# First retention stage: an addition ahead of each indirect transfer, one place for a group's eight scatters, and the keys' and queries' sums on VectorE

### Which function is being tuned?

```python
def _L0_tok_ref(token_ids, conv_w):        # a one-hot convolution of three taps: gathers of table rows
    for k in range(3):
        out = out + where(valid, table_k[ids shifted by k - 1], 0)
    return out

def _L0_attn_ref(X, Wq, Wk, Wv, gn_weight, gn_bias):   # 8 heads of 16
    q = xpos(X @ Wq)                        # x * cos + rot * sin
    k = group_norm(xpos(X @ Wk))            # over each head
    v = X @ Wv
    q = q * sigmoid(q)
    scores = einsum('bhsd,bhtd->bhst', q, k) * decay_matrix(S)
    return relu(einsum('bhst,bhtd->bhsd', scores, v) + X)

h = _L0_tok_ref(x, conv_w)
h = h + _L0_attn_ref(_layernorm(h), ...)
# the experts take _layernorm(h): each token goes to the 2 of 8 experts with the largest gate probability
gate_probs = softmax(x @ gate_w + gate_b); top_v, top_i = top_k(gate_probs, 2)
```

### What was edited?

GpSimd runs one addition on a spare piece of 128x128 f32 (part of `tv`, which is filled later) ahead of each gather and each scatter; each waits on the count of the one before. The eight scatters of a group stand together at the end of a step (group s-2), where before four stood there and four opened the next step. The sums of keys and of queries are VectorE's, straight after `k_rotate` and `place_tokens`, and after `find_index`.

```diff
             def gather(g):
                 p = g.par
-                pool.wait_ge(ids_ready, g.n + 1)
+                pool.wait_ge(ids_step, g.n * (GB + 1) + 1)
                 if g.is_past(2):
                     pool.wait_ge(h_ready, g.n - 1)
                 take_ids(g.after())
                 for b in range(GB):
+                    space_out(spare[:, 1, :], ids_step, g.n * (GB + 1) + (b + 2))
                     pool.indirect_dma_start(
...
             def scatter(g, parts):
-                if 0 in parts:
-                    pool.wait_ge(placed, g.n + 1)
-                    pool.sem_inc(pool_step)
                 for i in parts:
                     b, k = divmod(i, 2)
+                    if i == 0:
+                        pool.wait_ge(placed, g.n + 1)
+                    space_out(spare[:, 0, :], pool_step, g.n * (2 * GB) + (i + 2))
                     pool.indirect_dma_start(
...
-            def k_sum(g):
-                pool.wait_ge(krot_ready, g.n + 1)
-                if g.is_past(1):
-                    pool.wait_ge(kcen_ready, g.n)
-                pool.tensor_tensor(kx[:], kv[:, g.par, :, 0:D], kv[:, g.par, :, D:2 * D], ALU.add).then_inc(kx_ready, 1)
-
-            def q_sum(g):
-                pool.wait_ge(qrot_ready, g.n * 2 + 2)
-                if g.is_past(1):
-                    pool.wait_ge(q_ready, g.n)
-                pool.tensor_tensor(qx[:], qa[:], qb[:], ALU.add).then_inc(qx_ready, 1)
+            def space_out(x, step, n):
+
+                pool.wait_ge(step, n)
+                pool.tensor_tensor(x, x, x, ALU.add).then_inc(step, 1)
 
             def step(s):
-                if g := s.at(-3):
-                    scatter(g, range(GB, 2 * GB))
-                if g := s.at(1):
-                    q_sum(g)
                 if g := s.at(3):
                     gather(g)
-                if g := s.at(1):
-                    k_sum(g)
                 if g := s.at(-2):
-                    scatter(g, range(0, GB))
+                    scatter(g, range(2 * GB))
...
@@ VectorE
+            def k_sum(g):
+                dve.wait_ge(krot_ready, g.n + 1)
+                if g.is_past(1):
+                    dve.wait_ge(kcen_ready, g.n)
+                v.tensor_tensor(kx[:], kv[:, g.par, :, 0:D], kv[:, g.par, :, D:2 * D], ALU.add).then_inc(kx_ready, 1)
+
+            def q_sum(g):
+                dve.wait_ge(qrot_ready, g.n * 2 + 2)
+                if g.is_past(1):
+                    dve.wait_ge(q_ready, g.n)
+                v.tensor_tensor(qx[:], qa[:], qb[:], ALU.add).then_inc(qx_ready, 1)
...
                     find_index(g)
+                if g := s.at(1):
+                    q_sum(g)
                 if g := s.at(-1):
                     finish(g)
...
                     place_tokens(g)
+                if g := s.at(1):
+                    k_sum(g)
                 if g := s.at(0):
                     mask(g, 1, 0)
```

More of the change, by code:

```diff
@@ L122, in retention_phase @@
 def retention_phase(nc, h_all, w_all, routing, sent_d, ids_d, table_d, wq_d, wqs_d, wkkv_d,
-                    gn_w_d, gn_b_d, tabs_d, tabs_c_d, gate_w_d, gate_c_d, slot_c_d, tags_d):
+                    gn_w_d, gn_b_d, tabs_d, tabs_c_d, gate_w_d, gate_c_d, slot_c_d, tags_d, spare):
     with ExitStack() as ctx:
@@ L235, in retention_phase @@
         consts = sem("consts")
-        ids_ready = sem("ids_ready")
+        ids_step = sem("ids_step")
         tok_made = sem("tok_made")
@@ L321, in take_ids @@
                 pool.tensor_copy(cur_ids[:, g.par * GB:(g.par + 1) * GB],
-                                 ids[:, bass.ds(g.n * GB, GB)]).then_inc(ids_ready, 1)
+                                 ids[:, bass.ds(g.n * GB, GB)]).then_inc(ids_step, 1)
             def gather(g):
                 p = g.par
-                pool.wait_ge(ids_ready, g.n + 1)
+                pool.wait_ge(ids_step, g.n * (GB + 1) + 1)
                 if g.is_past(2):
@@ L347, in scatter @@
                         in_=xn_mid[:, g.par, b, :], in_offset=None).then_inc(scattered[g.par], 16)
-            def k_sum(g):
-                pool.wait_ge(krot_ready, g.n + 1)
-                if g.is_past(1):
-                    pool.wait_ge(kcen_ready, g.n)
-                pool.tensor_tensor(kx[:], kv[:, g.par, :, 0:D], kv[:, g.par, :, D:2 * D], ALU.add).then_inc(kx_ready, 1)
-            def q_sum(g):
-                pool.wait_ge(qrot_ready, g.n * 2 + 2)
-                if g.is_past(1):
-                    pool.wait_ge(q_ready, g.n)
-                pool.tensor_tensor(qx[:], qa[:], qb[:], ALU.add).then_inc(qx_ready, 1)
+            def space_out(x, step, n):
+                pool.wait_ge(step, n)
+                pool.tensor_tensor(x, x, x, ALU.add).then_inc(step, 1)
             def step(s):
-                if g := s.at(-3):
-                    scatter(g, range(GB, 2 * GB))
-                if g := s.at(1):
-                    q_sum(g)
                 if g := s.at(3):
                     gather(g)
-                if g := s.at(1):
-                    k_sum(g)
                 if g := s.at(-2):
-                    scatter(g, range(0, GB))
+                    scatter(g, range(2 * GB))
             pool.memset(ids[:, NB:], 0).then_inc(pool_step, 1)
+            pool.memset(spare, 0.0).then_inc(pool_step, 1)
             pool.wait_ge(ids_loaded, 16)
-            pool.wait_ge(pool_step, 1)
+            pool.wait_ge(pool_step, 2)
             take_ids(Group(0, 0, 0))
@@ L379, in _ @@
                 pool.wait_ge(scattered[i], (NG // 2) * (2 * GB) * 16)
+            pool.wait_ge(pool_step, NG * (2 * GB) + 2)
+            pool.wait_ge(ids_step, NG * (GB + 1) + 1)
         @block.tensor
@@ L2954, in build @@
                        routed.enter_context(nc.sbuf_tensor("ident_b", [P, P], F32)))
+            spare = tv[:, 0:2, :]
             retention_phase(nc, h_all, w_all, routing, sent, a["ids"].bitcast(U32), a["table"], a["wq"],
                             a["wqs"], a["wkkv"], a["gn_w"], a["gn_b"], a["tabs"], a["tabs_c"], a["gate_w"],
-                            a["gate_c"], a["slot_c"], a["tags"])
+                            a["gate_c"], a["slot_c"], a["tags"], spare)
             experts_phase(nc, routing, sent, done, a["pack"], a["fill_tags"])
```

### Where does the old version spend its time?

The page is one execution under the profiler, slowest core; times in us unless marked ns, Lnnn a source line. Parts: engine busy times, 40 slices in busy tenths (PEclk is TensorE's granted clock), DMA queues, the critical chain, the costliest instruction groups (busy, mean ns, idle before and its releaser), DMA issues. The chain is left out here.

```text
span 2258.1 us, 57460 instructions
## 1 busy us (share of the span) xinstructions
PE 2006.5 (89%) x19420; PEld 1513.2 (67%) x19420; DVE 1469.5 (65%) x4372; ACT 1340.2 (59%) x2844; POOL 1123.3 (50%) x1242
## 2 busy tenths in 40 slices
PE   4888878878878759999999968999999799999997
PEld 2555545555555547777777755777777589999997
DVE  3766666766767533333333337999999668888877
ACT  3655655555556322222222217999999589988985
POOL 4466566566555458887787862112112014333434
PEclk9998998989889769999999988999999899999999
DMA  2111111112111035555555641311110001111111
GB/s 80 55 54 54 58 55 55 55 54 60 51 53 47 29 105 167 166 163 163 161 160 158 164 136 49 132 41 37 46 37 28 6 25 39 44 39 39 39 48 39
DMA packets 113820, 168.88 MB, mean 75 GB/s; under 512 B 19235, under 2 KB 66748, under 8 KB 113573
## 3 DMA queue, kind: packets, MB, share of 16 engines
q1 hardware_dynamic: 87940, 105.22, 16.6%
q0 software_dynamic: 25760, 62.09, 8.6%
HBM read 121.92 MB, written 45.32 MB: 74 GB/s over the span
## 5 line engine op out<-in xcount | busy, mean ns | idle before, releaser
L344 POOL DMA_INDIRECT sent<-a_xn_mid,a_pos_cur x256 | 250.8, 980 | 94.1 <-issue 72.5
L1252 ACT ACTIVATE b_hT<-b_hbank,b_w 128x512 f32<-128x512 f32 (+1 forms) x156 | 98.3, 630 | 320.1 <-PE b_hbank L1222 267.3
L1196 POOL DMA_INDIRECT done<-b_y,b_row x270 | 264.2, 979 | 48.1 <-issue 43.7
L1232 PE MATMUL b_bank<-b_w,b_hT 128*128 128x128 f32 x2160 | 254.2, 275 | 0.9 <-DVE b_hT L1278 0.9
L1278 DVE TENSOR_SCALAR b_hT<-b_hbank,b_w 128x512 f32<-128x512 f32 (+1 forms) x156 | 105.7, 677 | 226.6 <-PE b_hbank L1222 206.4
L1232 PEld LDWEIGHTS b_bank<-b_w,b_hT 128*128 128x128 f32 x2160 | 247.5, 192 | 1.1 <-DVE b_hT L1278 1.1
L1222 PE MATMUL b_hbank<-b_xT,b_w 128*128 128x512 f32 (+1 forms) x624 | 247.2, 539 | 0.8 <-ACT b_xT L1259 0.8
L1485 POOL TENSOR_TENSOR c_k_early<-c_xn,c_k_decay 64x512 f32<-64x512 f32 x32 | 40.8, 1276 | 340.2 <-ACT c_xn L1692 340.2
L450 PE MATMUL a_bank<-a_wkkv,a_xT 128*128 128x384 f32 x256 | 122.4, 563 | 98.0 <-issue 86.3
L744 DVE TENSOR_TENSOR a_masked<-a_scores,a_tabs 128x1024 f32<-128x1024 f32 x128 | 154.7, 1220 | 45.9 <-remote 26.8
L1222 PEld LDWEIGHTS b_hbank<-b_xT,b_w 128*128 128x128 f32 x624 | 113.4, 192 | 87.5 <-issue 83.1
(11 more groups left out here) (245 smaller groups left out, 4728.9 us busy)
## 6 DMA issues: line engine op xcount, KB each, us to landing
b_w<-pack_dram SPq DMA_DIRECT2D x78, 258.0 KB
b_w<-pack_dram SPq DMA_DIRECT2D x78, 256.0 KB
c_rows<-done SPq DMA_DIRECT2D x32, 512.0 KB, 3.9
b_x<-sent SPq DMA_DIRECT2D x57, 260.0 KB
d_b_all<-b_rows SPq DMA_DIRECT2D x32, 256.0 KB, 3.4
out_dram<-h_all SPq DMA_DIRECT2D x32, 256.0 KB, 2.3
b_b<-pack_dram SPq DMA_DIRECT2D x78, 64.5 KB
tv<-tv_dram SPq DMA_DIRECT2D x1, 4736.0 KB, 16.0
```

The costliest lines, as they stand in the source:

```text
L344: pool.indirect_dma_start(out=sent_d, out_offset=bass.IndirectOffsetOnAxis(ap=pos_cur[:, g.par, b, k:k + 1], axis=0), in_=xn_mid[:, g.par, ...
L1196: pool.indirect_dma_start(out=done_d, out_offset=bass.IndirectOffsetOnAxis(ap=row[:, s.k, j:j + 1], axis=0), in_=y[:, s.par, j, :], in_off ...
L1232: m = nc.tensor.matmul(y_bank[s.par][:, j * D:(j + 1) * D], hT[:, c, j * P:(j + 1) * P], w[:, s.par, W2 + c * D:W2 + (c + 1) * D], start=( ...
```

### How fast was the old version?

| what | us |
|---|---|
| time, median of 3 runs (lowest, highest) | 2257.84 (2256.82, 2259.97) |
| the profiled execution: its own time, its span | 2260.11, 2258.1 |
| 300 to 500 us of the span: PE, DVE, ACT, POOL busy, of 200 us | 165.11, 138.09, 113.12, 118.88 |
| granted TensorE clock in that stretch, share of full speed | 0.90 |
| 800 to 1400 us (experts): PE, DVE, POOL busy, of 600 us; clock | 550.46, 221.36, 439.46; 0.94 |
| one sum of keys on POOL (L353), one of queries (L359), mean | 1.281, 1.263 |
| one gather's instruction on POOL (L332), mean | 0.981 |
| two starts of L842 in consecutive steps | 313.31, 337.91 |

### What happened to the run time?

Change in run time: -3.8%.

The changed kernel took 2171.31 us (median of 4 runs, 2167.65 to 2176.81) against 2257.33 us before (2256.67 to 2259.97): a ratio of 0.9619, with a 95% interval of 0.9597 to 0.9641, or 86 us less. The profiled span fell from 2258.1 to 2165.9 us. All of it lies in the first stage. Line 842 of before, now line 845, started last at 801.6 us and now does at 708.4 us; from there to the end were 1456.5 us and are 1457.5 us.

The account below looks back on a forecast made before the run. The prediction took a stall during GpSimd's bare run of scatters, with no engine full, to bound the step. Gaining 3 us less 0.3 for VectorE over 32 steps made 86 us: 2172 us, range 2120 to 2262.

Parts of the forecast that it names:

- The stall is tied to the bare run of transfers: First stage, VectorE before the gate's sum: additions end most of the idleness during eight back-to-back scatters, 3 of 4.2 us gained.
- The strongest way to the other side: First stage: stall stays, VectorE's 1.4 us and later scatters add about 0.5 us per step, 2274 us; chance of slower 0.16.
- GpSimd stays at 18 to 19 us of a step, off the path: First stage, GpSimd: twelve transfers with additions of 0.35 us cost about 18 us, and 2.5 us of sums leave.
- TensorE's 20 us a step is the floor: First stage: TensorE needs about 20 us of each 24.6 us step, so the step can fall no lower.
- The sums cost VectorE 1.4 us a step: First stage: VectorE takes two sums of about 0.69 us, busy for 17 of 24.6 us; some 0.3 us counted as loss.
- The sum: 32 steps shorter by 2.7 us each: First stage: 3 us of stall gained less some 0.3 for VectorE, over 32 steps 86 us, so 2172 us.

### Why was the prediction right in its sum and wrong on what limits it?

The main cause is this: while GpSimd issues its eight scatters 1.28 us apart, TensorE's semaphore updates arrive late from about the fourth on, the gate's by 3.60 us in the median, and what waits for TensorE stands still. The additions put the transfers 1.59 us apart, and the same updates are late by 0.01 us. Taking the additions out of the changed kernel, and nothing else, moved it from 2171.31 to 2345.44 us. With the two sums left on GpSimd, which the additions then fill, the additions gave 37 of the 86 us (2220.99 us); the other 49 us came when the sums went to VectorE.

- **The stall is tied to the bare run of transfers, and the additions remove most of it.** Right. VectorE's idle time before the gate's sum fell from 133.6 to 27.7 us in all. That was 3.3 us a step (one pass of the first stage's loop) where the prediction counted 3 of 4.2, and with only the additions of the change in place it fell to 34.3 us as well. The prediction couldn't say what was held up; the record of semaphore updates says that it is TensorE's messages, and not VectorE.
- **The strongest way to the other side was that the stall isn't tied to the spacing of the transfers, and stays.** It did not happen. With additions of 2, 128 and 256 elements the transfers stood 1.39, 1.59 and 1.81 us apart, and the gate's updates were late by 0.48, 0.01 and 0.01 us in the median.
- **GpSimd stays at 18 to 19 us of a step, off the path.** This is the step that failed. The addition took 0.48 us in the mean where 0.35 was estimated, and a transfer 1.01 us with 0.16 us of pause, so twelve of them make some 20 us and not 18. In the middle 200 us of the stage GpSimd waits for another engine for only 2.9 us, and TensorE now waits for late gathers (17.0 us). Additions of twice the length, 2.8 us more a step, cost 66 us. So GpSimd is on the path. That it alone keeps a step at 20.5 us isn't shown: late in the stage it waits again, 19.8 of 200 us, and a run with additions half as long again, on a slower chip, gave no clear cost by its ratio.
- **TensorE's 20 us a step is the floor, and a step is 24.6 us.** Both sizes were off. The 24.6 us were one pair of gate sums; the mean over the stage was 23.3 us. After the change TensorE was busy 174.73 of 200 us with steps of 20.5 us, so about 18 us a step. Its granted clock in that stretch rose from 0.90 to 0.98 of 2.4 GHz, while its busy time rose from 165.11 to 174.73 of 200 us. For each matmul on record that is 137 ns where it was 145 ns.
- **The sums cost VectorE 1.4 us a step, some 0.3 us of it in the time.** This took the sums for a small cost. Without the additions the kernel with moved sums took 87 us more than before. The queries' sum on GpSimd, with the wait ahead of it, had broken a run of twelve transfers into eight and four, and with it gone more of TensorE's updates came late: the turned keys' by 4.4 us in the median, where it had been 0.01 us. With the additions the move is a gain: it takes 2.5 us a step off a full GpSimd, and the kernel went from 2220.99 to 2171.31 us.
- **The sum: 32 steps shorter by 2.7 us each, 86 us in all, and so 2172 us.** It came out as measured, 86 us and 2171.31 us. The step became 23.3 - 20.5 = 2.8 us shorter in the mean. But GpSimd was taken to be off the path, and TensorE's floor and the step's length were both one to two us too large, and these errors pull in opposite ways. So the mechanism was foreseen, and the closeness of the number is in good part luck.

What stays open: whether TensorE's results or only its messages are late, and what holds them up, the writing of the transfers by GpSimd or the moving of the rows themselves. The records hold only the arrival of the update. No run makes the pause without an instruction either, so the runs show the spacing in time to matter, and an addition as one way to get it.

### What carries over to other kernels?

When several engines stop at once with no releaser among the engines' work, look at what GpSimd is issuing, and set the arrival of semaphore updates beside the ends of the instructions that send them. Count the longest unbroken run of indirect transfers: an instruction taken off GpSimd can join two runs and cost far more than it weighed (here, without pauses between the transfers, moving two additions of 1.3 us a step cost 87 us). Make the pauses between transfers as long as the updates need and no longer, and then see whether GpSimd has room for them, since a pause that cures one stall can make GpSimd the next limit.

### What did the runs show of the hardware?

- TensorE's semaphore updates can be late in a run of eight indirect transfers 1.28 us apart, the gate's by 3.60 us in the median and 5.01 us at most, while most updates of VectorE and ScalarE are 0.01 us late in the median. The Trainium skill, "SBUF — State Buffer", section "Who interferes with whom", states that TensorE and ScalarE never wait on anyone. It speaks of ports to SBUF, and these runs don't show a wait for a port; but whoever takes from it that GpSimd's transfers can't slow TensorE's part of a kernel goes wrong here, and the measurement decides.
- Where four bare gathers follow eight spaced scatters, the ranking matmuls' updates are 4.70 us late in the median, though these matmuls end about 1.05 us into the first gather.
- An addition of 128x128 on GpSimd took 0.41 us undisturbed and 1.44 us beside VectorE's rotation of the keys, which reads two operands from SBUF. The timeline of the changed kernel:

```profile
334.45 1.21 DVE L766 TENSOR_TENSOR a_kv<-a_kv,a_tabs 128x1024 f32<-128x1024 f32 x1
334.47 1.44 POOL L353 TENSOR_TENSOR tv<-tv 128x128 f32<-128x128 f32 x1
```

The Trainium skill, in the same section of "SBUF — State Buffer", says that a VectorE instruction with two SBUF inputs contends with a GpSimd instruction that reads SBUF. The trace agrees: the addition ends after the rotation, 1.0 us longer than its 0.41 us. That is where the mean of 0.48 us comes from, about 0.07 us on each of 384 additions, or 28 us of GpSimd's time: some 14 us of it stand beside the rotation, and nearly all the rest beside other VectorE instructions with two operands in SBUF, the moved sums among them. The 52 additions that started beside nothing but the masking of the scores, one operand of which lies in PSUM, lost 0.1 us in all.
- An instruction between two transfers shortened the pause that the profile puts down to "issue" ahead of each, from 0.30 to 0.17 us. An addition of only 2 elements still took 0.25 us in the mean.
